# 64 products of ones on TensorE, in the two pauses ahead of the MLP

## What was changed

A fourth and a fifth batch of products of ones join the three. The fourth, 44 products, stands on TensorE between `o2.1.7` and `resh.1` and begins when `o2.1.7` is made. The fifth, 20 products, stands between `resh.1` and `gu.0` and begins when the transposes of `resh.1` are made. Both write to the PSUM bank `y`, which nothing reads any more at that point, and no other engine waits for them.

```diff
-WARM = (18, 6, 36)
+WARM = (18, 6, 36, 44, 20)
...
-... T.o2.1.6 S.av2.1.7 T.o2.1.7 T.resh.1 T.gu.0
+... T.o2.1.6 S.av2.1.7 T.o2.1.7 T.warm.3 T.resh.1 T.warm.4 T.gu.0
...
-            warm=dict(),
+            warm=dict(T=("made",)),
...
             yield "resh"
+            if b == NB - 1:
+                hold("y", ("warm", 3), T_, "warm", 3, "made")
+                job("warm", 3)
             hold("o0", ("resh", b), V_, "resh", b, "lo")
             job("resh", b)
+            if b == NB - 1:
+                hold("y", ("warm", 4), T_, "warm", 4, "made")
+                job("warm", 4)
...
                 if kind == "warm":
                     pe.wait_ge(*V_.at("const", "ones"))
+                    if key[0] >= 3:
+                        pe.wait_ge(*(T_.at("o2", 1, NKV - 1, "made") if key[0] == 3 else T_.at("resh", 1, "made")))
+                        pe.wait_ge(*freed("y", "warm", key[0]))
                     for _ in range(WARM[key[0]]):
-                        e.matmul(bank["y"][:, 0:P], ones_bf[:], ones_bf[:], start=True, stop=True)
+                        ins = e.matmul(bank["y"][:, 0:P], ones_bf[:], ones_bf[:], start=True, stop=True)
+                    ins.then_inc(*T_.inc("warm", key[0], "made"))
```

More of the change, by code:

```diff
@@ L175 @@
 T.o2.1.0 T.av2.1.3 T.at2.1.4 T.as2.1.6 T.o2.1.1 T.o2.1.2 T.as2.1.7 T.at2.1.5 T.av2.1.4 T.o2.1.3 T.at2.1.6 T.av2.1.5
-S.av2.1.6 S.at2.1.7 T.o2.1.4 T.av2.1.6 T.at2.1.7 T.o2.1.5 T.av2.1.7 T.o2.1.6 S.av2.1.7 T.o2.1.7 T.resh.1 T.gu.0
+S.av2.1.6 S.at2.1.7 T.o2.1.4 T.av2.1.6 T.at2.1.7 T.o2.1.5 T.av2.1.7 T.o2.1.6 S.av2.1.7 T.o2.1.7 T.warm.3 T.resh.1 T.warm.4 T.gu.0
 T.gu.1 G.gu.0 G.gu.1 G.wsplit.70.G S.resh.1 V.res.1 V.resh.1 V.gu.0 V.gu.1 V.wsplit.69.V S.gu.0 S.gu.1 S.wsplit.69.V
```

## What the kernel has to compute

```python
x = layernorm(x + block_attention(x, Wq, Wk, Wv, Wo))
# second layer, on the chosen tokens alone
xs = x[b, idx]                                   # 2 x 128 rows of 512
h  = rms_norm(xs, ln1_w)
x1 = xs + causal_attention(h @ wq + bq, h @ wk + bk, h @ wv + bv) @ wo
h2 = rms_norm(x1, ln2_w)                         # "h" of the turns below
mlp = silu(h2 @ w_gate) * (h2 @ w_up) @ w_down   # 512 -> 2048 -> 512
gated = sigmoid(score) * (x1 + mlp) + (1 - sigmoid(score)) * xs
x = layernorm(x + x.at[b, idx].set(gated))
```

## Where the time went without the edit

| what | value |
|---|---|
| time, median of 3 runs | 1289.79 us (1289.53 to 1291.63) |
| time of the profiled execution | 1289.89 us |
| span of its instructions | 1288.1 us |
| mean granted TensorE clock | 0.995 |
| TensorE matmul busy | 1261.8 us (98%), 7,356 instructions |
| VectorE, ScalarE, GpSimd busy | 784.0 us (61%), 600.9 us (47%), 244.4 us (19%) |
| share of the chain that ended last: TensorE, VectorE, ScalarE | 85%, 6%, 4% |

### One profiled run, no edit

How to read it: one execution, slowest core, us unless ns; L and a number is a source line. 1 busy time by engine, 2 the same in 40 slices (tenths; PEclk the granted TensorE clock), 3 DMA queues, 4 the chain that set the end, 5 groups by cost and what they waited for, 6 DMA issues and landing times.

```text
span 1288.1 us, 19096 instructions
## 1 busy us (share of the span) xinstructions
PE 1261.8 (98%) x7356; PEld 1092.2 (85%) x7356; DVE 784.0 (61%) x2189; ACT 600.9 (47%) x1424; POOL 244.4 (19%) x218
## 2 busy tenths in 40 slices
PE   9999999999999999999999999999999999999897
PEld 8898989898989898887789898989898986556696
DVE  5556565656565656667676776655666579844243
ACT  5544445444444444545544444444444443526363
POOL 2101111111111020224220202111111106110164
PEclk9999999999999999999999999999999999999899
DMA  6101111010101011004230010101111125683253
GB/s 205 34 17 33 34 33 34 26 41 17 50 17 50 33 50 62 22 18 139 90 105 27 33 34 13 61 31 34 34 33 33 34 77 192 204 304 109 83 194 133
DMA packets 62443, 89.34 MB, mean 69 GB/s; under 512 B 3264, under 2 KB 36032, under 8 KB 62352
## 3 DMA queue, kind: packets, MB, share of 16 engines
q1 hardware_dynamic: 61936, 86.82, 20.2%
q0 software_dynamic: 416, 1.31, 0.3%
HBM read 79.20 MB, written 8.91 MB: 68 GB/s over the span
## 4 chain that ended last, share of the span: by engine, by line
PE 85%; DVE 6%; ACT 4%; DMA 2%; POOL 2%; issue 1%; SPq 0%; ACTq 0%; POOLq 0%
PE proj L1008 39%; PE y L1008 13%; PE o L1008 9%; PE s L1008 9%; PE tp L1097 6%; PE proj L1016 4%; DVE arena L1492 3%; PE s L1016 2%; ACT arena L1288 2%; DMA wraw<-in_L_ffn_w_up 1%; POOL arena L1808 1%; PE o L1016 1%; DVE products L1608 1%; ACT prob L1326 1%; DVE prob L1527 1%
## 5 line engine op out<-in xcount | busy, mean ns | idle before, releaser
L1008 PE MATMUL proj<-arena 128*128 128x256 f32 (+1 forms) x3408 | 623.4, 332 | 2.9 <-DVE arena L1492 2.9
L1008 PEld LDWEIGHTS proj<-arena 128*128 128x128 f32 x3408 | 520.8, 190 | 59.9 <-DVE arena L1492 4.6
L1326 ACT ACTIVATE prob<-prob,stat 128x384 f32<-128x384 f32 (+1 forms) x256 | 151.0, 590 | 429.0 <-DVE stat L1527 429.0
L1808 POOL TENSOR_TENSOR arena<-wraw,arena 128x1024 fp32r<-128x1024 f32 x75 | 182.1, 2437 | 825.7 <-ACT arena L1288 825.7
L1492 DVE TENSOR_TENSOR arena<-proj,arena 128x512 fp32r<-128x512 f32 (+1 forms) x256 | 142.6, 558 | 267.5 <-ACT arena L1288 265.1
L1008 PE MATMUL y<-arena 128*128 128x512 f32 x810 | 210.8, 395 | 0.3 <-DVE yacc L1579 0.3
L1492 DVE TENSOR_TENSOR arena<-tp,arena 128x384 fp32r<-128x384 f32 (+2 forms) x258 | 134.9, 523 | 100.9 <-ACT arena L1288 100.6
L1008 PE MATMUL o<-arena 128*128 128x256 f32 (+2 forms) x960 | 194.7, 322 | 0.0
L1008 PE MATMUL s<-arena 128*128 128x384 f32 (+2 forms) x870 | 191.4, 333 | 2.5 <-DVE arena L1492 2.1
L1288 ACT ACTIVATE arena<-proj 128x512 fp32r<-128x512 f32 (+1 forms) x256 | 124.2, 485 | 114.7 <-PE proj L1008 111.8
L1008 PEld LDWEIGHTS s<-arena 128*128 128x128 f32 x870 | 151.3, 188 | 19.7 <-DVE arena L1492 3.4
(11 more groups left out here) (158 smaller groups left out, 696.6 us busy)
## 6 DMA issues: line engine op xcount, KB each, us to landing
wraw<-in_L_attn_Wv SPq DMA_DIRECT2D x16, 512.0 KB, 3.3
wraw<-in_L_attn_Wo SPq DMA_DIRECT2D x16, 512.0 KB, 3.8
late<-in_L_ffn_wq SPq DMA_DIRECT2D x16, 512.0 KB, 6.3
late<-in_L_ffn_wo SPq DMA_DIRECT2D x16, 512.0 KB, 4.6
wraw<-in_L_attn_Wq SPq DMA_DIRECT2D x15, 512.0 KB, 3.3
wraw<-in_L_attn_Wk SPq DMA_DIRECT2D x15, 512.0 KB, 3.4
yacc<-in_L_attn_hidden_states SPq DMA_DIRECT2D x16, 256.0 KB, 3.1
y_dram<-yacc SPq DMA_DIRECT2D x16, 256.0 KB, 3.1
```

The lines of the kernel that those rows point to most:

```text
L1008: ins = e.matmul(out_ap, l[a], r[b], start=first and i == 0 and j == 0, stop=final and i == n - 1 and j == 2, skip_group_check=skip)
L1326: e.activation(prob[s][:, 0:n], prob[s][:, 0:n], ACT.Exp, bias=stat[:, 4 * s + 1:4 * s + 2], scale=-1.0, accum_out=stat[:, 4 * s + 2:4 * s ...
L1808: e.tensor_tensor(lo, wraw[n % RAW_SLOTS][:], hi.bitcast(F32), ALU.subtract).then_inc(*G_.inc("wsplit", n, "lo"))
```

## On the chip

About level: a run takes 0.19% less time than it did.

The kernel with the change takes 1287.26 us (median of 20 runs, 1286.52 to 1289.70), the kernel before 1289.55 us (median of 20, 1288.91 to 1292.16). The ratio is 0.9981, with a 95% interval of 0.9975 to 0.9987: about 2.4 us faster, and 1.7 to 3.2 us by the interval.

A forecast was written before the change was run, and what follows sets the result against it. TensorE sets the kernel's end, with a serial chain around the change; 0.20 + 2.50 = 2.7 us saved, less 0.1 us, gives 1289.79 - 2.6 = 1287.2 us. No range given; faster and same nearly equally likely, other cases 1289.8 and 1290.8 us.

The forecast's parts named there:

- the turns: Four transposes between the norm's wait and the gate products: 0.39 us of work at half clock, half lost, 0.20 us to gain.
- the products: First gate and up products after the transposes: 5.00 us of work in the slow stretch, half lost, 2.50 us to gain.
- losses behind: After the first gate and up products: an allowance of 0.1 us of the gain lost on the way.
- everything behind moves forward whole: After the first gate and up products: everything, the split weights' slots included, moves forward whole, with 0.1 us allowed for loss.
- both pauses need filling: Before transposes and gate products: 44 products (2.65 us) fit in 3.30 us, 20 (1.2 us) in 1.41; clock stays full.
- The rival of the prediction: Before the gate products: clock falls anyway, 20 products take 2.4 us, delaying them 1 us; 1290.8 us; no chance given.

## Afterwards

### Why the prediction was right, and which terms were off

**The main cause is shown.** By the medians the change is 2.3 us faster, and 1.9 us in a second measurement, because TensorE's clock no longer falls to half behind the 3.30 us in which TensorE waits for the norm that follows the last output product. With the pause filled the granted clock stays at 1.00, and the first 24 gate and up products last 3.18 us instead of 5.38 us, which is 2.20 us of the gain; the four transposes ahead of them (the turns) last 0.63 us instead of 0.76, and the part from the residual sum, which starts the norm, to the first gate product is 0.12 us shorter. With one product of ones in each pause in place of 44 and 20, and everything else as in the change, the clock fell, the 24 products lasted 5.35 us and the kernel took 1.0000 of the time before (0.9991 to 1.0009). The runs as a whole agree: the mean granted clock is 0.9949 over 33 runs of the kernel before and 0.9975 over all 31 runs of the change. The slow stretch of 6.8 us at half clock in 1288 us makes a difference of 0.0026.

**The sum.** The prediction was 1287.2 us, and 1287.26 us was measured. That it came so close is in part luck: 2.6 us were taken off 1289.79 us, a median of three runs, while the medians of twenty differ by 2.29 us, and the kernel before stands at 1289.55 us there. The prediction had put 2.50 us on the products and 0.20 us on the turns, 2.7 us in all, and taken 0.1 us off for losses behind. The traces show 2.20 and 0.12 us, 2.32 us in all. The mechanism is as predicted; the mis-sized term is the products', and the turns' is off by 0.08 us. The prediction said that half of every microsecond at half clock is lost, as if the products ran twice as fast at full clock. They don't: in the trace's records gate and up products start 213 ns apart at half clock and 120 ns apart at full clock. (A stretch of 2 us has 11 of them in it at half clock and 19 at full, those that reach over its edges counted in.) The full pace can be read from the chain of waits of the kernel after, in which TensorE's groups follow each other without a gap (start us, us, what; `proj` are gate and up products, `s` those of `down`):

```profile
1209.40 11.78 PE proj L1014 x96
1221.18 2.75 PE s L1014 x12
1223.93 5.75 PE proj L1014 x48
1229.68 2.75 PE s L1014 x12
```

5.75 us for 48 products are 120 ns each. About 23 products of the first 24 ran in the slow stretch (5.0 us at 213 ns), and 23 times 93 ns is 2.1 us; the rest is the first product, after which the second starts 379 ns later at half clock and 222 ns later at full. On this the Trainium skill, in "TensorE: Matmul & The Clock Gate", section "Wait — 56ns, not 53.3ns?", gives a start-to-start time of the columns over 1.2 GHz at half clock, and over 2.4 GHz plus about 2.5 ns at full. For 256 columns that is 213.3 ns, with which the trace agrees, and an estimate of 109 ns, where the trace has 120 ns; the measurement decides.

**That everything behind moves forward whole** held, and no 0.1 us was lost there. In the kernel before the chain of waits runs through the loading of the weights in this stretch:

```profile
1222.47 4.38 DMA wraw<-in_L_ffn_w_up
...
1239.73 4.98 DMA wraw<-in_L_ffn_w_up
...
1257.38 5.78 DMA wraw<-in_L_ffn_w_up
```

After the change it stays on TensorE, as the rows above show. From ScalarE's second silu of gate products to the last residual sum behind the MLP the profiled execution before took 61.48 us, and the one with a single product in each pause 61.13 us; the four others, in which the first 24 products lasted 3.16 to 3.22 us, took 60.87 us. Up to TensorE's last 24 `down` products, 56.56 us behind the second silu, all six traces keep the same time. The 0.61 us are lost behind that point, where in the kernel before TensorE waits for GpSimd's low part of their last operand, and after the change it does not (before, then after):

```profile
1273.25 2.91 PE L1008 MATMUL s<-arena 128*128 128x512 f32 x12
...
1275.62 0.73 POOL L1855 TENSOR_TENSOR arena<-works,arena 128x256 fp32r<-128x256 f32 x1 [0.44 <-ACT arena L1288]
...
1276.50 3.01 PE L1008 MATMUL s<-arena 128*128 128x512 f32 x12 [0.35 <-POOL arena L1855]
```

```profile
1272.02 5.63 PE L1014 MATMUL s<-arena 128*128 128x512 f32 x24
```

The loss goes with the slow start in six traces of six, but a link is not shown, and two things speak against it. The loads of weights fall behind at different places: in the kernel before the fourth is issued 12.42 us after the second silu and in the five others 11.61 or 11.62 us, also in the one with a single product in each pause, which has the same slow start and falls behind only at the tenth. And the median gained no more than the 2.32 us at the change itself (2.29 us, and 1.91 us in the second measurement), though the intervals would hold 0.6 us more. Whether the two belong together or met by chance stays open.

**That both pauses need filling** was taken over from the change, and is not so here. With the 44 products alone the clock stayed at 1.00 through the pause of 1.41 us, and the kernel took 0.9983 of the time before (0.9974 to 0.9992), against 0.9984 (0.9975 to 0.9993) for the whole change beside it. Beside the 44, the 20 products cost nothing and bring nothing that can be measured.

**The rival of the prediction**, in which the clock falls all the same and the 20 products run at half clock, did not come about with the 44 in place. With the 20 alone it did: they took 2.31 us (the prediction had 2.4) and held the first gate product back by 1.06 us. Its trace still came out ahead, 9.71 us instead of 10.81 us from the residual sum to the first silu, because the clock was back at full as the gate products began, about 3.4 us after its fall instead of 6.8 us; the prediction had not thought of that. That the work without a break brought it back sooner fits this one trace and is not shown further. The whole kernel took 0.9994 of the time before (0.9985 to 1.0003), which does not tell a small gain from none.

### What to carry to other kernels

Look for pauses of TensorE that end on the critical chain just ahead of dense products, and read the granted clock of the stretch behind them; what a filled pause can bring is the number of products in the slow stretch times the difference of their two measured paces (here 23 times 93 ns), not half of the stretch. Fill the pause from its start, at full clock, with products that end before the chain needs the engine; a fill that begins after the clock has fallen is itself paid at half clock, and here kept less than half of the gain in its trace (1.10 of 2.32 us). Try which pause is the one that counts: here the long one alone gave everything.

### What the runs showed of the hardware that was not expected

The length of a pause alone did not decide whether the clock fell. With the long pause filled, one of 1.41 us left it at 1.00; but some 130 us ahead of the change, in a part that no kernel here alters, TensorE waits 2.07 to 2.08 us for VectorE in every trace. Behind that wait the clock fell in four of six traces, and not in the other two. Stretches of the kernel before, and then of the kernel after:

```profile
1076.00:1078.00 2.00, 0.53 (x4) 0.46 (x4) 1.94 (x4) 0.00 (x0) 0.68 (x1) 1.00 0.12 44
1078.00:1080.00 2.00, 2.00 (x12) 1.70 (x11) 1.89 (x7) 0.42 (x2) 0.66 (x2) 1.00 0.33 106
1080.00:1082.00 2.00, 2.00 (x7) 0.99 (x6) 1.97 (x7) 1.86 (x3) 1.46 (x5) 1.00 0.41 156
```

```profile
1076.00:1078.00 2.00, 0.21 (x1) 0.22 (x2) 1.94 (x4) 0.00 (x0) 0.99 (x1) 1.00 0.29 108
1078.00:1080.00 2.00, 2.00 (x8) 1.60 (x8) 1.82 (x7) 0.38 (x1) 0.34 (x2) 0.66 0.15 38
1080.00:1082.00 2.00, 2.00 (x6) 1.41 (x6) 1.13 (x4) 0.49 (x2) 1.72 (x5) 0.50 0.59 224
```

From the end of that wait to the residual sum behind the last output product the four traces with the fall take 126.1 to 126.6 us, the two without it 125.4 and 125.5 us: about 0.9 us for the fall. With some 0.3 us from further ahead, this puts the residual sum of the kernel after at 1204.09 us instead of 1203.01 us. So a single pair of traces of such a kernel can hide a gain of 2.3 us by almost half (the profiled execution after is only 1.9 us shorter than that before, although 2.3 us were gained at the change and 0.6 us behind it), and the parts have to be compared stretch by stretch. All its runs fit this: of the 31 runs of the change, the 14 with a mean granted clock of 0.998 or 0.999 took 1287.25 us in the mean, and the 17 with 0.996 or 0.997, the profiled one among them, 1288.18 us. That it is this wait's fall which parts them was not tried.
